# A layernorm's f16 halves in a buffer apart from the scatter buffer, with two copies into it and POOL's norm steps moved among the slices

### Which function is being tuned?

```python
h = tok_ref(x)                                   # 16 x 939 x 128
h = h + attn_ref(layernorm(h))                   # causal, decayed
xt = layernorm(h).reshape(-1, 128)               # the second norm
shared = silu(xt @ sw1) * (xt @ sw3) @ sw2
_, idx = top_k(xt @ gate_w.T + biases, 2); topv, _ = top_k(xt @ gate_w.T, 2)
p = sigmoid(topv); p = p / p.sum(-1)
out = h + shared + sum_k p_k * expert[idx_k](xt)
```

### Which lines change?

The two f16 halves go to one buffer `split` of their own; `high_half` waits for the readers of `split` (the transposes and the copy of the batch before) and no longer for the sends. A new DVE copy, `first_rows`, brings both halves to the first place in `rows[z]`, and ACT's `second_rows` reads `split` in place of the first place; both wait for the sends of the batch before the last. The second norm's f32 buffer `xn2` becomes single. POOL sends 9 slices, then does the steps of the second norm, 2 slices, the steps of the first norm, and 5 slices (before: 12, 2 and 2).

```diff
-        xn2 = [sb(f"xn2{u}", [L, TILES, C]) for u in range(2)]
+        xn2 = sb("xn2", [L, TILES, C])
+        split = sb("split", [L, TILES, 2 * C], F16)
...
-        high = [rows[u][:, 0, :, 0:C // 2].bitcast(F16) for u in range(2)]
-        low = [rows[u][:, 0, :, C // 2:C].bitcast(F16) for u in range(2)]
+        high, low = split[:, :, 0:C], split[:, :, C:2 * C]
...
                     pool.wait_ge(dst_ready, b + 1)
-                    pool.wait_ge(xn2_copied, b + 1)
+                    pool.wait_ge(first_copied, b + 1)
+                    pool.wait_ge(second_copied, b + 1)
                     pool.wait_ge(ids_ready, b + 1)
-                    pool.wait_ge(low_ready, b + 1)
...
-                    send_rows(*s5, range(12))
+                    send_rows(*s5, range(9))
...
-                    send_rows(*s5, range(12, 14))
+                    send_rows(*s5, range(9, 11))
...
-                    send_rows(*s5, range(14, TOP * TILES))
+                    send_rows(*s5, range(11, TOP * TILES))
...
                 def high_half(b, z, used):
 
                     act.wait_ge(xn2_ready, b + 1)
+                    if positive(2 * b):
+                        act.wait_ge(xn2_t_psum, 2 * b)
+                        act.wait_ge(first_copied, b)
+                    nc.scalar.copy(high, xn2[:]).then_inc(high_ready, 1)
+
+                def second_rows(b, z, used):
+
+                    act.wait_ge(low_ready, b + 1)
                     if positive(used):
                         act.wait_ge(rows_sent[z], 16 * TOP * TILES * used)
-                    nc.scalar.copy(high[z], xn2[z][:]).then_inc(high_ready, 1)
-
-                def second_rows(b, z, used):
-
-                    act.wait_ge(low_ready, b + 1)
-                    nc.scalar.copy(rows[z][:, 1, :, 0:C].bitcast(F16), rows[z][:, 0, :, 0:C].bitcast(F16)).then_inc(xn2_copied, 1)
+                    nc.scalar.copy(rows[z][:, 1, :, 0:C].bitcast(F16), split[:]).then_inc(second_copied, 1)
...
-                    nc.vector.tensor_tensor(low[z], xn2[z][:], high[z], ALU.subtract).then_inc(low_ready, 1)
+                    nc.vector.tensor_tensor(low, xn2[:], high, ALU.subtract).then_inc(low_ready, 1)
+
+                def first_rows(b, z, used):
+
+                    dve.wait_ge(low_ready, b + 1)
+                    if positive(used):
+                        dve.wait_ge(rows_sent[z], 16 * TOP * TILES * used)
+                    nc.vector.tensor_copy(rows[z][:, 0, :, 0:C].bitcast(F16), split[:]).then_inc(first_copied, 1)
...
                 if s3:
                     add_half(s3[0], 1, P_O, o_psum, h2_ready)
                     means2(s3[0])
+                if s4:
+                    first_rows(*s4)
                 if s4 and last_batch(s4[0]):
                     send_places(*s4)
```

More of the change, by code:

```diff
@@ L200, in audio_tower @@
         slot_row, slot_w = (prob[1][0:1, n * TABLE:(n + 1) * TABLE].bitcast(I32) for n in range(2))
-        y_back = [[xn[0], xn[1]], [xn_dec[0], xn_dec[1]], [xn2[0], xn2[1]], [state[0], state[1]]]
+        y_back = [[xn[0], xn[1]], [xn_dec[0], xn_dec[1]], [xn2, split[:].bitcast(F32)], [state[0], state[1]]]
         ps = [ctx.enter_context(nc.psum_tensor(f"bank{i}", [C, 512], F32)) for i in range(8)]
@@ L235, in audio_tower @@
         y_psum, y_added = sem("y_psum"), sem("y_added")
-        xn2_copied, ids_ready = sem("xn2_copied"), sem("ids_ready")
+        first_copied, second_copied, ids_ready = sem("first_copied"), sem("second_copied"), sem("ids_ready")
         chosen_ready, place_psum, place_read, dst_ready = sem("chosen_ready"), sem("place_psum"), sem("place_read"), sem("dst_ready")
@@ L865, in norm2 @@
                     dve.wait_ge(rstd2_ready, b + 1)
-                    if positive(2 * b - 2):
-                        dve.wait_ge(high_ready, b - 1)
-                        dve.wait_ge(low_ready, b - 1)
+                    if positive(b):
+                        dve.wait_ge(low_ready, b)
                     for t in range(TILES):
-                        last = nc.vector.tensor_scalar(xn2[w][:, t, :], resid[0:L, b, t * C:(t + 1) * C],
+                        last = nc.vector.tensor_scalar(xn2[:, t, :], resid[0:L, b, t * C:(t + 1) * C],
                                                        mv2[:, t, 0:1], rstd2[:, t:t + 1], ALU.subtract, ALU.mult)
@@ L1134, in turn2 @@
                         pe.wait_ge(xn2_t_ready, 2 * b + o)
-                    for h, half in enumerate((high[z], low[z])):
+                    for h, half in enumerate((high, low)):
                         for j in range(HT):
```

### What did one profiled run look like?

How to read it: one execution, slowest core, us unless ns; L and a number is a source line. 1 busy time by engine, 2 the same in 40 slices (tenths; PEclk the granted TensorE clock), 3 DMA queues, 4 the chain that set the end, 5 groups by cost and what they waited for, 6 DMA issues and landing times.

```text
span 980.8 us, 22502 instructions
## 1 busy us (share of the span) xinstructions
PE 784.3 (80%) x6614; PEld 680.2 (69%) x6615; DVE 579.7 (59%) x2252; ACT 442.5 (45%) x711; POOL 584.2 (60%) x618
## 2 busy tenths in 40 slices
PE   5689978897788879787977544999999998999800
PEld 4577767776777767676756423999998887887700
DVE  4358846776577567566757362555555454766534
ACT  1556555555545555565546122444444443444300
POOL 2111755765576457555755773777777777767710
PEclk9899988999899899898979776999999999999955
DMA  6000210111022112310110132333333335798888
GB/s 249 21 21 22 58 49 26 54 56 51 23 56 54 37 32 57 92 28 25 37 36 27 40 93 64 105 107 101 106 102 107 106 101 143 185 229 215 204 182 228
DMA packets 104377, 86.54 MB, mean 88 GB/s; under 512 B 12790, under 2 KB 94116, under 8 KB 104055
## 3 DMA queue, kind: packets, MB, share of 16 engines
q1 hardware_dynamic: 77468, 45.61, 19.1%
q0 software_dynamic: 16192, 31.30, 10.6%
q10 hardware_dynamic: 10651, 8.90, 2.9%
HBM read 44.78 MB, written 42.32 MB: 89 GB/s over the span
## 4 chain that ended last, share of the span: by engine, by line
PE 26%; POOL 23%; issue 22%; DMA 11%; DVE 9%; ACT 4%; SPq 4%; POOLq 1%; DVEq 0%; ACTq 0%
POOL routed L437 15%; PE bank L1288 7%; PE bank L1023 4%; PE bank L1024 4%; PE bank L1025 4%; DMA routed<-rows,dst 3%; POOL results L485 3%; POOL rstd L471 2%; DMA results<-state,x_in 2%; SPq L385 2%; PE bank L1266 2%; DMA ret_t<-routed 2%; ACT rows L568 1%; DVE rows L813 1%; DVE stats L710 1%
## 5 line engine op out<-in xcount | busy, mean ns | idle before, releaser
L437 POOL DMA_INDIRECT routed<-rows,dst x256 | 261.7, 1022 | 182.3 <-issue 181.7
L485 POOL DMA_INDIRECT results<-state,x_in x190 | 186.9, 984 | 75.4 <-issue 53.6
L653 ACT COPY q_t<-bank 128x512 f16<-128x512 f16 x125 | 73.2, 586 | 185.8 <-PE bank L1266 180.8
L1023 PE MATMUL bank<-q_t,w_h 128*128 128x256 f16 x500 | 138.3, 277 | 0.1
L1024 PE MATMUL bank<-q_t,w_h 128*128 128x256 f16 x500 | 137.9, 276 | 0.0
L1025 PE MATMUL bank<-q_t,w_l 128*128 128x256 f16 x500 | 137.8, 276 | 0.0
L981 DVE TENSOR_TENSOR q_dec<-q_t,bank 128x512 f32<-128x512 f32 x63 | 43.2, 686 | 65.4 <-ACT q_t L660 52.0
L981 DVE TENSOR_TENSOR xn_t<-q_dec,bank 128x512 f32<-128x512 f32 x62 | 42.5, 686 | 65.2 <-ACT q_dec L660 61.2
L582 ACT ACTIVATE xn<-resid,shift,rstd 120x128 f32 (+1 forms) x128 | 51.0, 480 | 46.0 <-POOL shift L473 46.0
L485 POOL DMA_INDIRECT results<-state,ret_t x60 | 58.3, 972 | 20.0 <-issue 16.1
L992 DVE TENSOR_SCALAR state<-bank,x_in 128x128 f32<-128x128 f32 x190 | 57.9, 346 | 20.2 <-PE bank L1288 8.9
(11 more groups left out here) (156 smaller groups left out, 1916.1 us busy)
## 6 DMA issues: line engine op xcount, KB each, us to landing
x_in<-routed SPq DMA_DIRECT2D x95, 132.0 KB
x_in<-x_t SPq DMA_DIRECT2D x16, 480.5 KB, 4.0
xn<-results SPq DMA_DIRECT2D x16, 420.0 KB
xn_dec<-results SPq DMA_DIRECT2D x12, 420.0 KB
out<-resid ACTq DMA_DIRECT2D x10, 420.0 KB
routed<-rows,dst POOLq DMA_INDIRECT x256, 2.4
ret_t<-routed SPq DMA_DIRECT2D x30, 132.0 KB
results<-state,x_in POOLq DMA_INDIRECT x190
```

What stands on the lines that cost most here:

```text
L437: nc.gpsimd.indirect_dma_start(routed, bass.IndirectOffsetOnAxis(dst[v][:, n:n + 1], 0), rows[v][:, k, j, :], None, bounds_check=ROWS - 1, ...
L485: nc.gpsimd.indirect_dma_start(results, bass.IndirectOffsetOnAxis(xg[v][:, j, C:C + 1].bitcast(I32), 0), y_s[v % YS][:, j, :], None, bound ...
L653: nc.scalar.copy(xg_t[v % 2], P_T[v % 2][:].bitcast(F16)[:, 0:2 * R].rearrange("p (h r) -> p h r", h=2)).then_inc(xg_t_ready, 1)
L1023: nc.tensor.matmul(to, w_high, x[:, 0, :], start=True, stop=False)
```

### How long did it take before?

| | |
|---|---|
| time, median of 3 (range) | 983.45 us (983.17 to 983.93) |
| span of the profiled execution | 980.8 us |
| PE busy | 784.3 us (80%) |
| POOL busy | 584.2 us (60%) |
| DVE busy | 579.7 us (59%) |
| ACT busy | 442.5 us (45%) |
| chain that ended last | PE 26%, POOL 23%, issue 22%, DMA 11%, DVE 9%, ACT 4% |
| POOL `routed` L437, on that chain | 15% of the span |
| POOL `routed` L437, all | 261.7 us, 256 slices, 1022 ns each |

### What happened to the run time?

| | before | after |
|---|---|---|
| time, median | 983.31 us | 927.74 us |
| span of the profiled execution | 980.8 us | 926.1 us |

A forecast was written before the change was run, and what follows sets the result against it. It took a first-stage ring through POOL's slices, the landing and the halves as the bound. From 983.31 us, 48 us of DVE wait less 18 us for the copy plus 7 us from PE gave 946 us, range 926 to 967 us.

The forecast's parts named there:

- Where the chain closes: First stage: through POOL's 16 slices and norm steps, last slice's landing (2.29 us), high half, low half, places, next slices.
- 48.1 us is about the most they give together: First stage: landing removed and scale 3.9 us sooner shorten one DVE wait before the low half, 48.1 us over 14 iterations.
- PE's term: First stage: PE, at half clock after waiting for the halves, idles less and gives back some 0.5 us an iteration, 7 us.
- The new copy: DVE in the first stage, nearly full there: writing 2048 f16 per partition costs 1.3 us, 14 times, 18 us.
- gross gain: DVE's wait before the low half in the first stage: 48 us saved, before the copy's cost and PE's return.
- clock term: First stage: the 7 us PE gives back by idling less before running at half clock, some 0.5 us an iteration.
- Nothing in the second stage changes: Second stage: the change leaves it as it was, no gain or loss.
- The other side: First stage: copy takes 2.45 us, DVE sets the pace, only the landing's 1 us saved: 23 us more, 1006 us; slower 0.04.

### Why was the prediction right about the gain and mis-sized its parts?

**The main cause.** Before the change the first stage was a ring through POOL: 16 slices and the norm steps, then the landing of the last slice, the high half, the low half, the places, and only then the next slices. Its period was about 33 us in the middle of the stage, with POOL idle for 6.9 us of it. The change opens the ring by two parts together: the high half no longer waits for the sends, and five slices stand behind the first norm's scale, so that POOL sends them while ACT and DVE make the halves. POOL's pause fell to 1 to 2 us and the period to 28.3 us. Neither part does this alone. The buffer without the new order took 969.7 us (14 us less), the new order without the buffer 1000.1 us (16 us more), both 927.7 us (55.6 us less). With only the wait of the high half put back into the changed kernel it took 1002.1 us.

**Where the chain closes: right.** The prediction read that the chain runs through POOL's slices, the landing and the two halves, and that DVE idles ahead of the low half. This wait fell from 48.1 to 3.8 us.

**"48.1 us is about the most they give together": true of this wait, but not of the gain, for PE's term, 7 us, was a third of what it measured.** The two parts took 44.3 us off the wait of the low half, within the bound. But a wait in one list is only what the ring leaves over when the rest of that list is done, and the rest shrank too. DVE's wait for the gate scores fell from 83.0 to 61.6 us, by 21.4 us, where the prediction had put 7 us for all of PE. In the kernel before PE stood idle (1.15 and 2.66 us in one iteration) just ahead of the transposes and ran them and the next matmuls at the lower of its two clock levels: the stretch from the low half to the scores took 9.0 us at a granted clock of 0.81 in one iteration, against 7.4 us at 1.00 after the change. The mean granted clock from 70 to 500 us was 0.93 before and 0.99 after. The Trainium skill, page "TensorE: Matmul & The Clock Gate", section "HAM oscillation — how this bites in real kernels", describes such a loop, in which a wait in each round throttles PE again each time. The traces here agree in kind, though not in every round: two of twelve iterations in the middle of the stage kept 7.4 us before the change too.

**When the clock counts.** In the kernel before, keeping PE busy in that gap with 20 more transposes took the wait for the gate scores down by 9.6 us and left the time at 985.9 us (ratio 1.0016): POOL set the period, and DVE only waited longer for the high half. After the change the chain that ended last runs through this stretch. So the 21.4 us were not to be had by themselves; they lower the floor that the DVE and PE work sets once POOL is out of the way. The fill shows 9.6 us of them directly; that the rest is the clock too is read from the traces and was not tested.

**The new copy: half as dear as forecast.** It was put at 1.3 us (18 us in all), from a low half of 1.22 us with half the elements and an ACT copy of 1.90 us. It took 0.66 us, some 10 us in all. Copy and subtraction are not alike on DVE: the copy reads one f16 tensor and writes f16, the low half reads two tensors, one of them f32. By the Trainium skill, page "VectorE: DVE Perf Modes", section "Mode 4×_2P — both tricks at once", a one-source 16-bit operation within SBUF makes four results a cycle and a two-tensor one cannot; an estimate from its figures is 2048 / 4 / 0.96 GHz = 0.53 us, and the trace's 0.66 us agrees with that mode and not with a slower one.

**The sum.** Measured: 44.3 us from the wait of the low half, 21.4 us from the wait for the scores, less 15 x 0.66 = 10 us for the copy, which is 56 us of the 60.0 us between the first and the last low half; the other 4 us lie in smaller waits (those ahead of adding to `resid` fell from 11.1 to 6.5 us). The prediction had 48 - 18 + 7 = 37 us and so 946 us; the 927.7 us measured are 18 us below that, near the lower edge of its range of 926 to 967 us. Its gross gain was too large by 4 us, its copy too dear by 8 us and its clock term too small by 14 us: the two larger errors point the same way, so the sum was not saved by errors that cancel, but by a wide range.

**"Nothing in the second stage changes": off by 4.9 us.** From the last low half to the end it took 430.5 us against 425.6 us. About 2.2 us of this pass before the last slice starts (42.8 against 40.6 us), where POOL now runs further behind DVE; where the other 2.7 us come from was not tested. It is not the buffers alone, though the second stage also reads results back into `split` where it used the second `xn2`: with buffer and copies in place and the old order of the slices this part took 970.2 - 544.6 = 425.6 us.

**The other side.** The forecast's strongest way to a slower kernel was a copy of 2.45 us that takes the pace over to DVE. The mechanism is real and was underpriced: 1.19 us more on DVE ahead of the second hidden step cost 28.7 us. The instruction is paid nearly in full (1.1 us in the iterations in which the clock stayed up). In most others PE's wait, longer by it (2.52 us for 1.42 us), is followed by the lower clock (0.57 granted over four microseconds instead of 1.00), which is paid on top.

**What sets the pace now.** DVE's list, with ACT's halves and PE's steps between, is the chain that ended last after the change, and ACT's first norm, which waited 30.8 us for POOL's scale before, waited 1.4 us. A high half 0.65 us longer made the iteration 0.6 us longer. But POOL is close behind. After the change its scale is ready 0.33 us before ACT starts the first norm in most iterations, and where ACT does wait for the scale, it starts 0.19 to 0.20 us after it. So, as an estimate from these rows, POOL has some 0.14 us to spare: less work on DVE would bring little before POOL sets the pace again. No run tested this.

### What carries over to other kernels?

Find the ring first, then ask of each part of a change whether it opens the ring by itself. Moving work behind a signal helps only if nothing in the ring still waits for that work; with the wait left in, the same move cost 16 us. Don't take an engine's wait as the limit of a gain without pricing what the rest of its ring would take at full clock, look how far the next list is behind the one that sets the pace, and price a DVE instruction by the row of one with the same number and type of inputs. Once PE's gaps are short, be careful with small additions ahead of a PE wait, for they can cost more than their own time.

### What did the hardware show that was not expected?

- PE fell to half clock behind a single idle gap of 2.52 us (matmuls of 128x480 at 0.58 to 0.61 us instead of 0.37 us) in most iterations, and stayed at full clock behind gaps of 1.42 us; in two iterations it stayed up behind a gap of 2.51 us too.
- A DVE copy of 120x2048 f16 took 0.66 us, ACT's copy of the same shape 1.90 us, and a DVE reduction over half as many f16 elements 1.19 us.
- Eight ACT copies of 120x128 took 1.68 us together where the first norm's eight instructions of that width took 3.17 us.
